# Attention inner loop: values and sums of two key blocks in one step, side work of two steps in the other

**Profile.** The page is one execution under the profiler, slowest core; times in us unless marked ns, Lnnn a source line. Parts: engine busy times, 40 slices in busy tenths (PEclk is TensorE's granted clock), DMA queues, the critical chain, the costliest instruction groups (busy, mean ns, idle before and its releaser), DMA issues.

```text
span 2026.1 us, 29644 instructions; the slowest of 8 cores (1983.9 to 2026.1 us)
## 1 busy us (share of the span) xinstructions
PE 1580.5 (78%) x9228; PEld 504.3 (25%) x9228; DVE 1038.7 (51%) x1684; ACT 1212.4 (60%) x1299; POOL 339.1 (17%) x242
## 2 busy tenths in 40 slices
PE   0167677668716946889999999899999999993997
PEld 0033332112102312222223222232332222220222
DVE  3145648872614441554684657437544745436334
ACT  1145446558604843676867767778776667773552
POOL 1000006569962000110000000100001001102000
PEclk9989888778857967896999979899999999996899
DMA  9822213223333167731200200431225224504546
GB/s 160 155 63 73 84 55 98 84 100 122 124 15 79 41 76 141 114 56 14 24 9 4 25 14 9 85 46 33 25 24 66 25 45 45 66 16 145 173 143 226
DMA packets 186243, 146.82 MB, mean 72 GB/s; under 512 B 136509, under 2 KB 164285, under 8 KB 184530
## 3 DMA queue, kind: packets, MB, share of 16 engines
q0 software_dynamic: 77696, 51.49, 17.6%
q1 hardware_dynamic: 95056, 84.84, 15.3%
q10 hardware_dynamic: 13344, 8.60, 1.6%
HBM read 138.91 MB, written 46.83 MB: 92 GB/s over the span
## 4 chain that ended last, share of the span: by engine, by line
PE 57%; DVE 17%; DMA 9%; issue 5%; ACT 4%; another core or an unknown queue 3%; POOL 2%; SPq 2%; DVEq 0%; ACTq 0%; POOLq 0%
PE PO L708 12%; PE PS L680 12%; PE PD L713 6%; PE PG L608 3%; PE PG L593 3%; PE PG L428 3%; PE PG L391 2%; DMA FA<-x 2%; DMA mt_scr<-FA 2%; PE PS L648 2%; PE PG L370 2%; SPq L1409 2%; PE PG L511 2%; PE PG L416 2%
## 5 line engine op out<-in xcount | busy, mean ns | idle before, releaser
L1350 ACT ACTIVATE pt<-PS 128x1024 bf16<-128x1024 f32 x1024 | 1026.0, 1026 | 563.3 <-PE PS L680 489.2
L680 PE MATMUL PS<-qt,kt 64*128 64x512 bf16 x2048 | 441.3, 411 | 118.1 <-ACT pt L1350 72.0
L708 PE MATMUL PO<-pt,vt 128*64 128x512 bf16 x2048 | 441.9, 428 | 6.9 <-DVE osb L783 6.9
L680 PEld LDWEIGHTS PS<-qt,kt 64*128 64x128 bf16 x2048 | 103.1, 94 | 480.9 <-issue 478.4
L713 PE MATMUL PD<-pt,ones 128*32 128x512 bf16 x2048 | 215.5, 411 | 0.0
L708 PEld LDWEIGHTS PO<-pt,vt 128*64 128x64 bf16 x2048 | 114.5, 108 | 279.0 <-issue 279.0
L739 DVE CAST r_q<-PG 128x512 bf16<-128x512 f32 x112 | 77.2, 690 | 149.2 <-PE PG L511 48.0
L788 DVE RECIPROCAL dsb<-PG 128x512 f32<-128x512 f32 x32 | 107.4, 3355 | 28.3 <-PE PG L416 28.2
L635 PE MATMUL PS<-idbf,FA 128*128 128x128 bf16 x256 | 22.8, 241 | 121.5 <-ACT FA L1331 121.5
L1477 POOL TENSOR_SCALAR FA<-FA,mv,r 128x1024 f32<-128x1024 f32 x16 | 61.6, 3847 | 298.8 <-DMA FA<-x 298.8
L370 PE MATMUL PG<-ckv,wk 128*128 128x512 bf16 x256 | 81.4, 407 | 25.8 <-DVE r_q L739 9.9
(11 more groups left out here) (222 smaller groups left out, 1737.6 us busy)
## 6 DMA issues: line engine op xcount, KB each, us to landing
FA<-x SPq DMA_DIRECT2D x48, 512.0 KB, 3.5
sg_scr<-FA SPq DMA_DIRECT2D x16, 512.0 KB, 2.8
a_scr<-FA SPq DMA_DIRECT2D x16, 512.0 KB, 3.9
mt_scr<-FA SPq DMA_DIRECT2D x32, 256.0 KB
FA<-fw POOLq DMA_DIRECT2D x32, 256.0 KB, 4.5
FA<-fw POOLq DMA_DIRECT2D x8, 1024.0 KB, 8.8
FA<-sg_scr SPq DMA_DIRECT2D x16, 512.0 KB, 5.6
FA<-a_scr SPq DMA_DIRECT2D x16, 512.0 KB, 6.6
```

Of the source, the lines that this page charges most:

```text
L680: m = e.matmul(sb_[:, h * 512:(h + 1) * 512], kt[64 * h:64 * h + 64, p % 2, kc * 128:(kc + 1) * 128], qt[64 * h:64 * h + 64, p % 2, qb * 5 ...
L708: m = e.matmul(PO[64 * h:64 * h + 64, :], vt[:, p % 3, kc, 64 * h:64 * h + 64], pt[:, i % RING, h * 512:(h + 1) * 512], start=(kc == 0), s ...
L1350: e.activation(pt[:, i % RING, :], s_bank(i), AF.Exp, scale=0.125).then_inc(sem["a_ex"], 1)
```

**Old kernel.**

- time, median of 3 runs (lowest to highest): 2023.03 us (2016.24 to 2034.67)
- the profiled execution: its time, its span: 2027.75 us, 2026.1 us (slowest of 8 cores; the cores span 1983.9 to 2026.1)
- PE matmul busy / weight load busy: 1580.5 us (78%) / 504.3 us (25%)
- DVE / ACT / GpSimd busy: 1038.7 us (51%) / 1212.4 us (60%) / 339.1 us (17%)
- exponentials, line 1350: 1024 of 1026 ns each
- chain that ended last: PE 57%, DVE 17%, DMA 9%, issue 5%, ACT 4%

**Task.**

```python
x = L0_attn_x                                   # (4, 4096, 1024)
xn = _layernorm(x)
s = _L0_attn_ref(xn, ...)
#   c_q, c_kv = h @ w_down_q.T, h @ w_down_kv.T      (512 wide)
#   q, k, v   = up-projections, 16 heads of 64, rope on q and k
#   attn      = softmax(einsum('bhqd,bhkd->bhqk', q, k) * scale)
#   out       = einsum('bhqk,bhkd->bhqd', attn, v) @ w_out.T + residual
g = _silu(_L0_ffn_ref(xn, ...))
#   router picks 511 tokens; attention among them; gelu MLP 1024-4096-1024; scatter
x = x + s * g
```

**Change tried.** A step with an even key block issues its scores and the side pieces of two steps; a step with an odd key block issues its scores, the values of two key blocks and their sums. The first two steps of a unit keep one side piece each, and the last two key blocks of a unit are done in step 1 of the next one. `p_av` now counts pairs of key blocks, so the waits on it change. The quotient of a unit becomes due at step 4 of the next one, not at step 2.

```diff
     def step(self, i):
...
-        if kc == 2 and u > 0:
+        if kc == 4 and u > 0:
             self.due.append(u - 1)
...
             m.then_inc(sem["p_sc"], 1)
-            if kc < 2:
+
+            if kc == 0:
+                side.step(i)
+            elif kc == 1:
                 if u > 0:
-                    tensor_av(e, u - 1, NKC - 2 + kc)
-            elif kc == 3:
-                tensor_av(e, u, 0)
-            elif kc == 4:
-                tensor_av(e, u, 1)
-                tensor_av(e, u, 2)
-            elif kc > 4:
-                tensor_av(e, u, kc - 2)
-            side.step(i)
+                    tensor_av(e, u - 1, NKC - 2)
+                side.step(i)
+            elif kc % 2 == 0:
+                side.step(i)
+                side.step(i + 1)
+            else:
+                tensor_av(e, u, kc - 3)
         tensor_av(e, NU - 1, NKC - 2)
-        tensor_av(e, NU - 1, NKC - 1)
...
-        e.wait_ge(sem["a_ex"], i + 1)
+        e.wait_ge(sem["a_ex"], i + 2)
...
-        for h in range(2):
-            m = e.matmul(PO[64 * h:64 * h + 64, :], vt[:, p % 3, kc, 64 * h:64 * h + 64], pt[:, i % RING, h * 512:(h + 1) * 512],
-                         start=(kc == 0), stop=(kc == NKC - 1), tile_position=(0, 64 * h), skip_group_check=True)
-        if kc % 2 == 1:
-            for strip in range(4):
...
+        for odd in range(2):
+            for h in range(2):
+                e.matmul(PO[64 * h:64 * h + 64, :], vt[:, p % 3, kc + odd, 64 * h:64 * h + 64], pt[:, (i + odd) % RING, h * 512:(h + 1) * 512],
+                         start=(kc + odd == 0), stop=(kc + odd == NKC - 1), tile_position=(0, 64 * h), skip_group_check=True)
+        for strip in range(4):
+            h, odd = divmod(strip, 2)
+            m = e.matmul(PD[32 * strip:32 * strip + 32, :], ones[:, 0:32], pt[:, (i + odd) % RING, h * 512:(h + 1) * 512],
+                         start=(kc == 0), stop=(kc == NKC - 2), tile_position=(0, 32 * strip), skip_group_check=True)
         m.then_inc(sem["p_av"], 1)
...
-            e.wait_ge(sem["p_av"], NKC * (u + 1))
+            e.wait_ge(sem["p_av"], NKC // 2 * (u + 1))
...
-                e.wait_ge(sem["p_av"], i - RING + (2 if i % 2 == 0 else 1))
+                e.wait_ge(sem["p_av"], (i - RING) // 2 + 1)
```

More of the change, by code:

```diff
@@ L701, in tensor_av @@
         i = u * NKC + kc
-        e.wait_ge(sem["a_ex"], i + 1)
+        e.wait_ge(sem["a_ex"], i + 2)
         if kc == 0 and u > 0:
             e.wait_ge(sem["v_fl"], u)
-        if kc % 2 == 0 and qb == 0:
+        if qb == 0:
             e.wait_ge(sem["v_turn"], TURN[("v", p // 2, kc // 2)])
-        for h in range(2):
-            m = e.matmul(PO[64 * h:64 * h + 64, :], vt[:, p % 3, kc, 64 * h:64 * h + 64], pt[:, i % RING, h * 512:(h + 1) * 512],
-                         start=(kc == 0), stop=(kc == NKC - 1), tile_position=(0, 64 * h), skip_group_check=True)
-        if kc % 2 == 1:
-            for strip in range(4):
-                h, odd = divmod(strip, 2)
-                m = e.matmul(PD[32 * strip:32 * strip + 32, :], ones[:, 0:32], pt[:, (i - 1 + odd) % RING, h * 512:(h + 1) * 512],
-                             start=(kc == 1), stop=(kc == NKC - 1), tile_position=(0, 32 * strip), skip_group_check=True)
+        for odd in range(2):
[6 more added lines that the diff above has]
+                         start=(kc == 0), stop=(kc == NKC - 2), tile_position=(0, 32 * strip), skip_group_check=True)
         m.then_inc(sem["p_av"], 1)
```

**Outcome.** Run time went down by 3.3%.

The changed kernel took 1955.41 us (median of 4 runs, 1945.54 to 1957.82), beside 2019.63 us for the kernel before: a ratio of 0.9665, 95% interval 0.9597 to 0.9733, so about 64 us less by the medians and 68 us by the ratio. The forecast was 1930 us, 93 us less than the 2023.03 us known then. The profiled execution took 1955.09 us, and its slowest core spans 1953.5 us.

A forecast was written before the change was run, and what follows sets the result against it. PE was taken to bound the loop's second half and to wait for others in the first. Savings of 70, 18 and 12 us, together about 100 us, less 7 us for later bank waits, gave 1930 us, range 1893 to 1978 us.

The forecast's parts named there:

- pairs of key blocks that PE paces: Attention loop, about 290 of 512 pairs of key blocks in its PE-bound 780 us: 0.24 us less each, 70 us less.
- the other pairs: Attention loop, 220 pairs waiting mostly for ACT, DVE or transfers: granted a third of the gain, 18 us less.
- the quotient: Due two steps later, it should find its operand ready, where PE lost 33.8 us; part only moves, so 12 us less.
- later bank waits: Waits for banks that come later after the change: 7 us taken off the gain of about 100 us.
- the start of a group: PE beginning a group of side or values matmuls: about 0.14 us each, beyond 0.20 us per further side matmul or values pair.
- the strongest way to the other side: Two side pieces outrun DVE's emptying of two banks; ACT idles about 0.35 us in most pairs: near 2060 us; slower given 0.06.

**Why the prediction was close, and which term was too large.**

The forecast was 1930 us with a range of 1893 to 1978 us; 1955 us was measured. The sum was 70 us for pairs of key blocks that PE paces, 18 us for the other pairs and 12 us for the quotient, less 7 us for later bank waits: 93 us against 64 us measured.

**The main cause: PE starts fewer groups of matmuls.** The forecast priced the start of a group at 0.14 us and counted 0.24 us a pair, for one values group and one side group fewer. In the profile after, four values matmuls in one group last 0.55 us, and two groups of two lasted 0.68 us; five side matmuls last 1.18 us, and a group of two and one of three lasted 1.28 us. That is 0.23 us. Over the loop PE starts 511 values groups and 320 side groups fewer, and its own time fell by 98.3 us, 68.6 us of it on values and 21.3 us on side pieces. A run of the whole change with only the sums set between the two values pairs, so that their groups are parted again and every matmul stays, put PE's time on values back from 302.8 to 364.4 us. It took 1984 us, 29 us more than the whole change (35 us on the mean of the cores), with a ratio of 0.9846 to the kernel before. Where the values stand in the order is therefore not what helped.

**The pairs that PE paces: right.** The forecast had 290 such pairs and 70 us, less 7 us. In the trace before, 304 of 511 pairs have PE idle for under 5% of their time and ACT not always busy. To see what these pairs gave, the kernel after is compared with the run in which only the quotient came later, since pairs picked for their pace in one trace shift in any other. They became 62 us shorter. This sum depends on where one pair is cut from the next (here at the exponential of an even key block; cut at its scores, the three kinds of pairs give 60, 7 and -11 us, but cut at odd key blocks the saving moves out of the pairs that PE paces). Whole units of 32 steps do not depend on it: the unit in which PE was idle for only 0.2 us (number 23 from 0), all of it at full clock, went from 48.6 to 45.1 us, 0.22 us for each of its 16 pairs.

**The other pairs: the step that failed.** The forecast granted them a third of the gain, 18 us. In 131 pairs ACT was busy for over 94% of the time in the trace before; by the same cut they gave nothing (6 us longer), and the 76 that remain gave nothing either (0.0 us in sum, from 25 us shorter to 18 us longer on single cores). The timeline after shows why ACT's pairs gain nothing, in a stretch where a pair has no side piece:

```profile
867.23 10.53 ACT L1350 ACTIVATE pt<-PS 128x1024 bf16<-128x1024 f32 x11
...
869.63 0.62 PE L709 MATMUL PO<-pt,vt 128*64 128x512 bf16 x4
870.18 0.40 PE L713 MATMUL PD<-pt,ones 128*32 128x512 bf16 x4
870.52 0.39 PE L680 MATMUL PS<-qt,kt 64*128 64x512 bf16 x2
871.14 0.39 PE L680 MATMUL PS<-qt,kt 64*128 64x512 bf16 x2 [0.24 <-ACT pt L1350]
871.46 0.62 PE L709 MATMUL PO<-pt,vt 128*64 128x512 bf16 x4
...
872.35 0.39 PE L680 MATMUL PS<-qt,kt 64*128 64x512 bf16 x2
873.14 0.39 PE L680 MATMUL PS<-qt,kt 64*128 64x512 bf16 x2 [0.41 <-ACT pt L1350]
```

Eleven exponentials run with hardly a gap, 0.96 us each, so a pair lasts 1.8 to 2.0 us; what PE saves turns into the 0.24 and 0.41 us that it waits ahead of the second scores. Before the change the same pairs on the same core lasted 1.83 us each, and now 1.83 and 2.00 us in turn. The change even costs a little here: the next scores stand behind four values and four sums matmuls, 0.89 us after the values begin, and in every other pair an exponential starts 1.08 us after the one before it, where it was 0.92 us. In the first ten of the loop's 32 units (584 us), where PE is idle for 183 us, the whole change brought 8 us.

**The new waits.** PE's idle time in the loop rose from 275.6 to 305.5 us, although the later quotient alone lowers it to 263.2 us. Each part of the change brings its own: merged values with one side piece a step reach 290.8 us, doubled side pieces with unmerged values 280.2 us (both with the later quotient). On the mean of the cores, against the later quotient alone, the merged values raise the waits of the scores for ACT from 66.7 to 91.7 us, and the doubled side pieces raise those of the side pieces for the reciprocal from 12.0 to 22.5 us. So no single part is to blame, and the strongest way to the other side that the forecast named, doubled side pieces outrunning DVE so that the gain is eaten, did not come about: with doubled side pieces and the later quotient, but unmerged values, the kernel was faster than before by a ratio of 0.9859. The collision does exist where DVE has work of its own. A stretch of the timeline after, where one unit follows another:

```profile
1040.09 0.61 PE L391 MATMUL PG<-wv,ckv 128*128 128x256 bf16 x4
...
1040.94 0.68 DVE L992 SCALAR_TENSOR_TENSOR FA<-PG,FA 128x512 f32<-128x512 f32 x1
1041.54 0.68 DVE L782 COPY dsb<-PD 128x512 f32<-128x512 f32 x1
1041.77 0.60 PE L391 MATMUL PG<-wv,ckv 128*128 128x256 bf16 x4 [1.06 <-DVE FA L992]
```

The second side piece waits 1.06 us for a bank that DVE empties late, behind a rope, and the scores behind it wait with it. Leaving out half of each exponential in both kernels raised the worth of the change, on the mean of the cores, from 63.2 to 78.9 us; so ACT's pace takes about 16 us, though on the slowest core the rise, from 68 to 79 us, is not clear of noise. The rest of the new waits is on DVE by the rows (its side work, the copies and the 3.35 us reciprocal). No run took that away, so this share is read from the trace and not shown by an experiment.

**The quotient: right in size alone, wrong in its surroundings.** The forecast kept 12 us of the 33.8 us that PE lost ahead of the quotient. That the loop gave the same is partly luck, since the size was a guess. Moving the quotient alone shortens the loop by 12.4 us on the mean of the cores in its profile (1659.9 to 1647.5), but not the slowest core's time (ratio 0.9991). With the whole change but the quotient at its old step, the kernel took 20 us more on the mean of the cores, in two runs. The parts do not add either: beyond the later quotient, merged values shorten the loop by 53.2 us and doubled side pieces by 20.6 us, both together by 55.9 us. With the merged values in place, doubling the side pieces adds only 2.7 us to the loop, less than these runs can tell from nothing in the time.

**What to carry to other kernels.**

When TensorE sets the pace with matmuls of several tile shapes, order the work by shape: price a group by its start, read from start to start, and count the groups that a new order removes. Then sort the steps by what paces them and credit the saving only where that engine has no idle time: here a unit without idle time gave 0.22 us a pair, and the first ten units, with PE idle for 183 of 584 us, gave 8 us in all. Look also at what a merged group delays: the scores behind it came later, and where ACT sets the pace that cost a little. Moving a short dependent piece later is worth as much as its next neighbour lets it be, so measure it in the order in which it will stand.

**What the runs showed of the hardware.**

Beginning a group of matmuls of another shape of tile costs PE about 0.13 us for values at full clock, since one more pair of values in a running group costs 0.21 us (0.557 us for a mean group of four, 0.342 us for one of two, in units 19 to 28 of the loop, counted from 0). Most of it goes with the change of shape, and not with the change of work. In the trace after, at full clock and without a wait, two full-array side matmuls of 512 columns last 0.54 us from start to start when a group of another shape follows (376 groups on the eight cores), and 0.44 us when other side work of the same shape follows (136 groups). Two groups of the same line show it; the first has the quotient's full-array matmuls behind it and lasts 0.45 us, the second the scores with their tiles of 64 rows, and lasts 0.54 us:

```profile
1044.17 0.61 PE L391 MATMUL PG<-wv,ckv 128*128 128x256 bf16 x4
1044.62 1.02 PE L416 MATMUL PG<-dsb,msum 128*128 128x512 f32 x2
...
1047.10 0.61 PE L391 MATMUL PG<-wv,ckv 128*128 128x256 bf16 x4
1047.64 0.39 PE L680 MATMUL PS<-qt,kt 64*128 64x512 bf16 x2
```

The Trainium skill, page "TensorEngine Tiling (Array Packing)", section "Tiling Modes", says that a change of the tiling mode, as opposed to a change of tile, drains the engine. The rows agree: the scores, values, sums and nearly all side pieces each use the array in another mode, and where the mode stays the 0.10 us is gone. The page gives no time for it.

The granted clock moved too, and not simply with PE's waits. In units 10 to 18 of the loop, PE was at the lower of its two levels for 67.7 of 423.8 us before and for 32.1 of 394.2 us after, on the mean of the cores, although its idle time there rose from 36.2 to 44.9 us; the same 576 scores matmuls took 113.6 us of its own time before and 98.2 us after. Before the change the lower level was most frequent at steps 2 to 5, where PE had stood waiting for the copies: 2.2 us a unit, and 0.6 us after. But the later quotient alone, which took that wait away, still left 59.8 us at the lower level in these units, so the wait for the copies does not explain the fall, and its cause stays open. In the first ten units it went the other way, from 203 to 217 us. Over the loop the lower level fell from 325.5 to 305.5 us; the records put it at half of the upper one, so this is worth 10 us at the most, an estimate. The 68.6 us on values are not the clock's: at full clock alone, groups of two took 0.343 us and groups of four 0.554 us over the loop, 0.132 us less for each of 511 pairs.
